# Time mixing: numerators and denominators multiplied in one VectorE operation

## What was changed

GpSimd's `cross` goes away, with its two calls and the waits of both sides. VectorE's `multiplied` now writes a tile `crossed` of numerators and denominators in one operation: all four halves of `frac` (2 x 256 elements) are multiplied by the two halves of the denominators in reversed order, which are broadcast over the first axis. Row 0 of the result holds the crossed numerators, and the first half of row 1 holds the denominators' product; its second half holds the same product again. The order of VectorE's instructions is otherwise kept, `mixed_values(qm, 0, ...)` behind `multiplied1` included.

```diff
--- before.py
+++ after.py
@@ -245,9 +245,8 @@
         state = bufs("state", [P, 2 * T + 2])
         frac = bufs("frac", [P, 2, T])
         recip = bufs("recip", [P, T // 2])
-        product = bufs("product", [P, T // 2])
-        crossed = bufs("crossed", [P, T])
-        BOTH_STEP, VALUE_STEPS, POOL_VALUES = (4, 9), 16, U
+        crossed = bufs("crossed", [P, 2, T])
+        VALUE_STEPS, POOL_STEPS = 16, 3 * U
         r_tanh = bufs("r_tanh", [P, T])
         y_cols = bufs("y_cols", [P, T])
         x1 = bufs("x1", [P, NT, D])
@@ -980,7 +979,7 @@
 
                 def step(parts, n, m, c, r):
                     p1 = Chain(pool, pool_rwkv[1], n, 3)
-                    p2 = Chain(pool, pool_rwkv[2], m, POOL_VALUES + 3 * U)
+                    p2 = Chain(pool, pool_rwkv[2], m, POOL_STEPS)
                     p3 = Chain(pool, pool_rwkv[3], c, 3 * U)
                     def find_places(r):
                         turn_tiles = bass.ds(r * TURN_TILES, TURN_TILES)
@@ -1017,11 +1016,6 @@
                                                     bass.IndirectOffsetOnAxis(ap=slots[:, t:t + 1], axis=0),
                                                     rows_now[u][:, j, :], None).then_inc(scattered, 16)
 
-                    def cross(u):
-                        pool.wait_ge(vec_m, m * VALUE_STEPS + BOTH_STEP[u])
-                        p2.step(pool.tensor_tensor(in_halves(crossed[u][:, :]), in_halves(frac[u][:, 0, :]),
-                                                   in_halves(frac[u][:, 1, :])[:, ::-1, :], ALU.mult))
-
                     if "R" in parts and "C" in parts and follows(r):
                         find_places(r - 1)
                         scatter(r - 1, 0)
@@ -1031,12 +1025,8 @@
                         norm_scales(p1, both_mean_var[:, :, :, :].rearrange("p u j k -> p (u j) k"),
                                     both_rstd[:, :, :].rearrange("p u j -> p (u j)"),
                                     both_shift[:, :, :].rearrange("p u j -> p (u j)"), EPS_TM, U * NT, R["rstd1"][0])
-                    if "M" in parts:
-                        cross(0)
                     if "R" in parts and "C" in parts and follows(r):
                         scatter(r - 1, 1)
-                    if "M" in parts:
-                        cross(1)
                     if parts == "CR":
                         q = Chain(pool, pool_slots)
                         pool.wait_ge(slot_sq_ready, SC)
@@ -1147,22 +1137,22 @@
 
                 def multiplied(q, u, both):
                     q.wait(both)
-                    return q.step(dve.tensor_tensor(product[u][:, :], frac[u][:, 1, 0:T // 2],
-                                                    frac[u][:, 1, T // 2:T], ALU.mult))
+                    halves = frac[u][:, :, :].rearrange("p f (h t) -> p f h t", h=2)
+                    return q.step(dve.tensor_tensor(crossed[u][:, :, :].rearrange("p f (h t) -> p f h t", h=2), halves,
+                                                    halves[:, 1:2, ::-1, :].to_broadcast([P, 2, 2, T // 2]), ALU.mult))
 
                 def inverse(q, u, product_run):
                     q.wait(product_run)
-                    return q.step(dve.reciprocal(recip[u][:, :], product[u][:, :]))
+                    return q.step(dve.reciprocal(recip[u][:, :], crossed[u][:, 1, 0:T // 2]))
 
                 def receive(q, m, u):
                     dve.wait_ge(R["r_done"][u], m + 1)
-                    dve.wait_ge(pool_rwkv[2], m * (POOL_VALUES + 3 * U) + u + 1)
-                    return q.step(dve.scalar_tensor_tensor(crossed[u][:, :], r_tanh[u][:, :], 1.0,
-                                                           crossed[u][:, :], ALU.add, ALU.mult))
+                    return q.step(dve.scalar_tensor_tensor(crossed[u][:, 0, :], r_tanh[u][:, :], 1.0,
+                                                           crossed[u][:, 0, :], ALU.add, ALU.mult))
 
                 def mixed_values(q, u, received):
                     q.wait(received)
-                    dve.tensor_tensor(in_halves(y_cols[u][:, :]), in_halves(crossed[u][:, :]),
+                    dve.tensor_tensor(in_halves(y_cols[u][:, :]), in_halves(crossed[u][:, 0, :]),
                                       recip[u][:, :].unsqueeze(1).to_broadcast([P, 2, T // 2]), ALU.mult
                                       ).then_inc(R["y_ready"][u], 1)
 
@@ -1310,7 +1300,6 @@
                         places(r)
                     if "M" in parts:
                         both1 = both_parts(qm, 1, state1)
-                        assert (both0, both1) == BOTH_STEP
                         multiplied1 = multiplied(qm, 1, both1)
                         mixed_values(qm, 0, received0)
                         inverse(qm, 1, multiplied1)
```

## The computation

```python
def _wkv(k, v, w, u):
    def step(carry, kv_t):
        aa, bb, pp = carry
        kt, vt = kv_t
        ww = u + kt
        q = jnp.maximum(pp, ww)
        e1 = jnp.exp(pp - q)
        e2 = jnp.exp(ww - q)
        out = (e1 * aa + e2 * vt) / (e1 * bb + e2)
        ww2 = pp + w
        q2 = jnp.maximum(ww2, kt)
        e1b = jnp.exp(ww2 - q2)
        e2b = jnp.exp(kt - q2)
        return ((e1b * aa + e2b * vt, e1b * bb + e2b, q2), out)
    ...
    _, outs = jax.lax.scan(step, init, (kT, vT))
    return jnp.swapaxes(outs, 0, 1)
...
h = _ln(x, ln1_g, ln1_b)
h1 = _time_shift(h)
xk = h * tm_mix_k + h1 * (1.0 - tm_mix_k)
...
k = xk @ tm_Wk
v = xv @ tm_Wv
r = xr @ tm_Wr
wkv = _wkv(k, v, -jnp.exp(time_decay), time_first)
x = x + jax.nn.sigmoid(r) * wkv @ Wo
...
x = _layernorm(x + _L0_attn_ref(x, ...), axis=-1)
x = _layernorm(x + _L0_ffn_ref(x, ...), axis=-1)
x = _layernorm(x + _L1_attn_ref(x, ...), axis=-1)
x = _layernorm(x + _L1_ffn_ref(x, ...), axis=-1)
```

## The kernel as it stood

| | before |
|---|---|
| median of 3 runs | 693.49 us (692.81 to 694.52) |
| the profiled execution, its own time | 694.78 us |
| its span in the trace | 693.1 us |
| PE (TensorE matmul) busy | 615.5 us, 89% |
| DVE (VectorE) busy | 468.3 us, 68% |
| ACT (ScalarE) busy | 361.7 us, 52% |
| POOL (GpSimd) busy | 268.1 us, 39% |
| mean granted TensorE clock | 0.958 of full speed |

### Its profile

How to read it: one execution, slowest core, us unless ns; L and a number is a source line. 1 busy time by engine, 2 the same in 40 slices (tenths; PEclk the granted TensorE clock), 3 DMA queues, 4 the chain that set the end, 5 groups by cost and what they waited for, 6 DMA issues and landing times.

```text
span 693.1 us, 14723 instructions
## 1 busy us (share of the span) xinstructions
PE 615.5 (89%) x3979; PEld 498.6 (72%) x3980; DVE 468.3 (68%) x1567; ACT 361.7 (52%) x803; POOL 268.1 (39%) x546
## 2 busy tenths in 40 slices
PE   4489999888762999999787999999999999999995
PEld 3377788776652999999445777778777777787773
DVE  4799998999533555455246677777787777777642
ACT  3479887898541544444013554554455545554452
POOL 1334766677564121210334333433344334432201
PEclk9699999999785999999999999999999999999998
DMA  5181122111014877775100000000000000000000
GB/s 148 33 244 47 54 65 72 53 53 55 31 61 155 253 232 231 236 235 174 28 8 8 9 17 17 9 8 15 15 15 15 15 15 8 12 12 9 9 8 16
DMA packets 39170, 46.73 MB, mean 67 GB/s; under 512 B 5152, under 2 KB 30816, under 8 KB 39136
## 3 DMA queue, kind: packets, MB, share of 16 engines
q1 hardware_dynamic: 35232, 39.24, 18.6%
q0 software_dynamic: 3328, 6.82, 3.4%
q10 hardware_dynamic: 576, 0.26, 0.1%
HBM read 34.58 MB, written 7.80 MB: 61 GB/s over the span
## 4 chain that ended last, share of the span: by engine, by line
PE 39%; DVE 8%; issue 2%; POOL 1%; ACT 0%; DMA 0%; DVEq 0%; POOLq 0%; ACTq 0%
PE banks L1564 8%; PE banks L1570 5%; PE banks L1699 5%; PE banks L1686 4%; PE banks L1598 4%; PE banks L1584 3%; DVE token_peak L1945 2%; PE banks L1546 2%; PE banks L1630 1%; PE banks L1664 1%; PE banks L1692 1%; DVE moments_e L1853 1%; PE banks L1620 1%; PE banks L1590 1%; DVE summed_e L1938 1%
## 5 line engine op out<-in xcount | busy, mean ns | idle before, releaser
L463 PE MATMUL banks<-xg_cols,w 128*128 128x128 f32 x624 | 77.3, 278 | 0.3 <-ACT xg_cols L497 0.3
L490 ACT ACTIVATE gate<-banks,b_cols 128x128 f32<-128x128 f32 x156 | 44.6, 368 | 57.6 <-PE banks L463 57.6
L463 PEld LDWEIGHTS banks<-xg_cols,w 128*128 128x128 f32 x624 | 74.0, 195 | 0.6 <-issue 0.6
L522 DVE SCALAR_TENSOR_TENSOR hidden<-banks,b_cols,gate 128x128 f32<-128x128 f32 x156 | 44.0, 344 | 43.0 <-ACT gate L490 42.8
L1570 PE MATMUL banks<-ffn_w,act_cols 128*128 128x128 f32 x512 | 66.2, 278 | 0.7 <-ACT act_cols L1721 0.7
L1570 PEld LDWEIGHTS banks<-ffn_w,act_cols 128*128 128x128 f32 x512 | 60.6, 192 | 7.9 <-issue 6.4
L1564 PE MATMUL banks<-slots_cols,ffn_w 128*128 128x512 f32 x128 | 64.1, 606 | 0.8 <-ACT slots_cols L1736 0.8
L1721 ACT ACTIVATE act_cols<-banks 128x512 f32<-128x512 f32 x64 | 38.2, 597 | 28.6 <-PE banks L1564 28.6
L548 POOL DMA_DIRECT2D xg<-sorted_x x40 | 21.9, 547 | 79.1 <-PE banks L472 58.6
L1787 POOL TENSOR_TENSOR rstd_b<-mean_var_b,eps 128x2 f32<-128x2 f32 x16 | 3.1, 197 | 105.4 <-DVE mean_var_b L1856 105.4
L453 PE MATMUL banks<-w,hidden 128*128 x312 | 41.3, 275 | 0.5 <-DVE hidden L522 0.5
(11 more groups left out here) (249 smaller groups left out, 1538.7 us busy)
## 6 DMA issues: line engine op xcount, KB each, us to landing
w<-w_dram SPq DMA_DIRECT2D x39, 512.0 KB, 4.6
xg<-sorted_x POOLq DMA_DIRECT2D x40, 64.0 KB, 4.0
sorted_y<-y_rows SPq DMA_DIRECT2D x39, 64.0 KB, 3.7
x_in_rows<-x_dram SPq DMA_DIRECT2D x16, 128.0 KB, 2.1
x_res<-x_dram SPq DMA_DIRECT2D x16, 128.0 KB, 2.2
xa<-normed SPq DMA_DIRECT2D x16, 128.0 KB, 2.1
out_dram<-final SPq DMA_DIRECT2D x16, 128.0 KB, 1.8
stage<-normed SPq DMA_DIRECT2D x14, 128.0 KB, 2.1
```

Source lines behind the costliest of these rows:

```text
L463: last = pe.matmul(bank(u, k, c * P, (c + 1) * P), w1[parity][u][:, lo:lo + P], xg_cols[u][:, :], start=True, stop=True)
L490: act.activation(gate[u][:, c, :], bank(u, 2, c * P, (c + 1) * P), ACT.Sigmoid, bias=b1_cols[:, bass.ds(e1 * GC + XC + c, 1)]).then_inc(ga ...
L522: last = dve.scalar_tensor_tensor(hidden[u][:, c, :], bank(u, 1, c * P, (c + 1) * P), b1_cols[:, bass.ds(e1 * GC + c, 1)], gate[u][:, c, : ...
```

## Measured

The kernel needs nearly the same time, 0.41% less.

The changed kernel takes 690.43 us (median of 8 runs, 688.94 to 691.95). Eight runs of the kernel before beside it give 693.12 us (691.51 to 694.71). The ratio is 0.9959, 95% interval 0.9943 to 0.9976: 2.7 us, or 0.41%, faster.

A forecast was written before the change was run, and what follows sets the result against it. VectorE was taken to bound the time mixing stage, its change carried straight to the end: 5.9 - 3.0 - 4.2 = -1.3 us, and half a microsecond for GpSimd's other work, giving 691.7 us, range 689.3 to 695.2 us.

The forecast's parts named there:

- within 0.3%: Outcome class for the whole kernel's time against the kernel before, chance 0.47; faster by over 0.3% had 0.40, slower 0.13.
- The wide operation costs what the sum of two 512-element operands costs: VectorE, time mixing: the new 512-element operation takes 689 ns where the 128-element product took 322 ns, 16 times, +5.9 us.
- the forecast's two terms: VectorE, time mixing: the removed wait for GpSimd's crossed numerators, -3.0 us, and the shortened y_cols, -4.2 us.
- The wait of 3.0 us goes, and nothing takes its place: VectorE ahead of the multiplication by tanh: no more waiting for GpSimd's crossed numerators, tanh assumed ready, -3.0 us.
- y_cols falls from 0.95 to 0.42 us in eight of sixteen: VectorE's y_cols for the first sequence, stretched while GpSimd crosses the second's numerators: 8 x 0.53 us come back, -4.2 us.
- Half a microsecond for GpSimd's other work: GpSimd loses 16 operations of about 0.78 us, so scatters and norm scales may come a little sooner: half a microsecond gained.
- The strongest way to the other side: y_cols stays at 0.95 us, or the reversed, broadcast operand costs as much more: +2.9 us, 696.4 us; no chance of its own.

## Review

### Why the prediction was right, and where its sum was short

The kernel became 2.7 us faster (693.12 to 690.43 us, ratio 0.9959, interval 0.9943 to 0.9976). Forecast were 1.8 us, a time of 691.7 us and a range of 689.3 to 695.2 us, with "within 0.3%" as the likeliest class. Direction and range held; the gain is half as large again as the forecast one, and it fell just outside the class that had the most weight. The interval of the ratio corresponds to 1.7 to 4.0 us, so a gain of 1.8 us is not excluded by it.

**The main cause.** GpSimd's crossing of the numerators cost VectorE more than the crossing costs on VectorE itself: VectorE waited for it, and VectorE's own operations took longer beside it. The steps from one kernel to the other were measured one at a time (the last kernel beside its own runs of the kernel before, median 693.12 us):

| kernel | time, us | step, us |
|---|---|---|
| before | 693.06 | |
| + operation of 512 elements in place of the product of 128 | 699.97 | +6.9 |
| + VectorE uses its own result and does not wait for GpSimd's (GpSimd still crosses) | 695.84 | -4.1 |
| + GpSimd's crossing gone: the changed kernel | 690.43 | -5.4 |

The last step ends no wait for GpSimd's result and takes no work from VectorE, and it is the largest gain: the collision of GpSimd's crossing with VectorE's operations on two SBUF operands. In the two traces VectorE is busy for 148.4 and 143.5 us between the first sum that writes `frac` and the last `y_cols`, and idle for 11.8 and 11.9 us. Four operations account for it: `y_cols` 2.1 us, the multiplication by tanh 1.5 us, a routing step of 32 elements 0.8 us, and the wide operation itself 0.6 us. It carries the result. The step above it is not the removed wait alone, as GpSimd's crossing falls on other operations of VectorE in those two kernels. With the crossing there as work that nobody waits for, the changed kernel is 2.8 us slower than the kernel before; without it, 2.7 us faster.

**The wide operation costs what the sum of two 512-element operands costs** (forecast 689 ns in place of 322 ns, +5.9 us in all): the duration is right, 689 ns, and the reversed, broadcast operand adds nothing. Its price in time is not a constant, however. Beside GpSimd's crossing it cost 6.9 us, and after the crossing was removed 1.3 us (690.43 against 689.16 us for the kernel with neither; the runs of the two overlap, so the 1.3 us are rough). In four of the seven turns that can be compared both of those take the same time to within 0.05 us (20.66 us in two of them), because TensorE and ScalarE run through the same sequence at the same pace once VectorE has written the channel mixing's input; without the wide operation VectorE only waits 0.48 us per turn more for TensorE's channel mixing result. In the forecast VectorE alone bounded the stage, and each term went straight into the sum. This step failed: once the crossing is gone, TensorE and ScalarE set the pace in most turns. The sum came near the measured gain in part by luck: taking the crossing away alone gave 3.9 us where the forecast's two terms give 7.2, and the wide operation then cost about 1.3 us where it has 5.9.

**The wait of 3.0 us goes, and nothing takes its place** was right: the idle time before the multiplication by tanh went from 3.0 to 0.0 us. The term was too small by what hangs on it. In each of the four turns with the wait, the stretch between the two operations that write `frac` was 5.33 or 5.34 us before and is 4.44 or 4.45 us in the kernel that only lacks GpSimd's crossing: 0.89 us each, 3.6 us in all, against 0.74 us each that the idle column showed. The multiplication behind the wait took 0.43 for 0.36 us, and the rest, about 0.08 us, is the overlap of one VectorE operation with the next (each starts a little before the one ahead of it ends), which a wait breaks.

**y_cols falls from 0.95 to 0.42 us in eight of sixteen** was right to the digit: the mean went from 684 to 418 ns, 16 x 0.266 = 4.3 us. That the cause is the moment was shown by moving `y_cols` behind the reciprocal in the kernel before, with all work kept: 389 ns, though the time fell by only 1.3 us, as VectorE waited longer for TensorE in some turns. That a crossing beside it stretches it fits the Trainium skill, "SBUF — State Buffer", section "Who interferes with whom": a VectorE instruction with two SBUF inputs contends with a GpSimd instruction that reads SBUF, and the one that came second blocks until the other is done. The traces agree as to who is hit: `y_cols` with both inputs in SBUF took 0.95 us for 0.42, while the operation that writes `take`, with one input in PSUM, took 0.68 us beside a crossing and 0.67 us without one. As to the blocking, a crossing that ended at 88.83 us had `y_cols` beside it end at 89.11 us, 0.28 us later, where it takes 0.42 us alone: most of it came behind the crossing, not all. The runs do not separate the crossing's reads of SBUF from its write.

**Half a microsecond for GpSimd's other work**, whose scatters and norm scales would come sooner, is not shown by any run: ScalarE waited 14.4 us for the scales before and 13.3 us after, and nothing shows that as time of the kernel. What the forecast left out is the other direction: VectorE's wide operation holds GpSimd up as well (a four-element step took 0.66 for 0.26 us). In the changed kernel VectorE waits nowhere for GpSimd; with the wide operation put into the kernel before, the crossing started 0.4 us later for it, and so the wait stayed at 3.0 us and the wide operation cost its full price.

**The strongest way to the other side**, `y_cols` staying slow at 696.4 us (above the stated range), did not come. The changed kernel with GpSimd's crossing as extra work took 695.8 us, but that the numbers are close is partly luck: `y_cols` was slow there in four turns and not in eight, and other operations took longer in its place.

What the profiled executions alone suggest, 693.1 - 689.4 = 3.7 us, is more than the medians give. The profiled execution of the kernel before took 694.78 us, above all of its other runs (691.51 to 694.74 us).

### What to carry to other kernels

Work moved from VectorE to GpSimd is not free to VectorE, even where nobody waits for it: look for one VectorE group whose durations come in two sizes, and for the GpSimd operation that runs beside the long ones. Here the same 256 elements took 0.42 and 0.95 us, and a 0.4 us longer VectorE operation was a fair price for taking GpSimd out. And price a removed operation and an added one together: when the removal lets another engine set the pace, part of the gain is lost, and part of the added work is paid from what would have been lost (here about 1.3 us in place of 6.9).

### What the runs showed of the hardware

- A hold-up runs both ways. GpSimd's crossing took 784 ns on average in the kernel before, with its product of 128 elements, 1034 ns with the 512-element operation in its place, and 1204 ns as extra work in the changed kernel. Durations on GpSimd are rough in a profile, but the starts agree: the step behind the one that took 0.66 for 0.26 us began 0.74 us after it in place of 0.35 us.
- The same step of GpSimd's norm scales (four elements) took 1.04 us in one turn and 2.03 us in another, where VectorE's scan over 513 elements, with both inputs in SBUF, ran beside it. The kernel before, turn 2:

```profile
59.97 1.23 DVE L1131 TENSOR_TENSOR_SCAN state<-keep_state,take 128x513 f32<-128x513 f32 x1
59.98 2.03 POOL L977 TENSOR_TENSOR rstd<-rstd,neg_half 128x4 f32<-128x4 f32 x1
```

- Operations that do not have two SBUF inputs kept their time beside a crossing: the one that writes `take`, with an input in PSUM, in the kernel before, and the reciprocal, with one input, in the kernel with `y_cols` moved (0.94 us where nothing crosses):

```profile
62.33 0.77 POOL L1022 TENSOR_TENSOR crossed<-frac 128x256 f32<-128x256 f32 x1
...
62.44 0.68 DVE L1125 TENSOR_TENSOR take<-take,banks 128x512 f32<-128x512 f32 x1
```

```profile
110.45 0.80 POOL L1022 TENSOR_TENSOR crossed<-frac 128x256 f32<-128x256 f32 x1
...
110.70 0.95 DVE L1155 RECIPROCAL recip<-product 128x128 f32<-128x128 f32 x1
```
